# Keys evicted, transposed and multiplied with the first memory layer in each step, in place of a weight product made once

## What was changed

`wkm` and the work that made it are gone. In each step the keys are evicted to `kk` (times 0.5), transposed by TensorE, evicted to `turned_k` (times 2) and multiplied with `mem_w0` in f32. The hidden projection comes later in the step, after the transposes of the output gradient; ScalarE takes its SiLU after that, and `retrieve_x` comes earlier. In the first stage the weighted keys are made from `kk` in place of from PSUM. The combination writes the bank of the values, and VectorE adds its result after the last scan. At the start the values' weights are loaded second, and the first tokens through ScalarE's queue.

```diff
-        wkm = [sb(f"wkm_{half}", KD * DI, F32R) for half in ("high", "low")]
+        turned_k = sb("turned_k", GW)
@@ sync
             for k in range(KD):
                 sp.dma_start(keys_raw[0][:, k, :], in_rows[:, k, 0:GW]).then_inc(k_in[k], 16)
-            sp.dma_start(sg[:, :], store_g).then_inc(sg_in, 16)
-            window_in(0, 0, 1)
-            sp.dma_start(w01[:, 0:DH], mem_w0).then_inc(w0_in, 16)
-            window_in(1, 1, PRE)
+            values_in(0)
...
@@ scalar
+            window_in(0, 0, 1)
+            act.dma_start(sg[:, :], store_g).then_inc(sg_in, 16)
+            window_in(1, 1, PRE)
+            act.dma_start(w01[:, 0:DH], mem_w0).then_inc(w0_in, 16)
...
             def keys(n):
                 act.wait_ge(pe_k, n + 1)
+                if 2 <= n < 2 + EARLY:
+                    act.wait_ge(pool_kw, 2 * (n - 1))
+                nc.scalar.activation(kk[n % 2][:, :], b_mix[:, :], ACT.Copy, scale=0.5).then_inc(act_k, 1)
+
+            def keys_columns(n):
+                act.wait_ge(pe_kT, n + 1)
+                nc.scalar.activation(turned_k[:, :], b_T[:, :], ACT.Copy, scale=2.0).then_inc(act_kT, 1)
+
+            def weighted_keys(n, s):
+                act.wait_ge(act_k, n + 1)
...
+                    ins = nc.scalar.activation(kk_w[n % 3][:, s, hs], kk[n % 2][:, hs], ACT.Copy,
+                                               scale=tw_v[:, i, s, hg * HPG + h:hg * HPG + h + 1])
+                ins.then_inc(act_kw, 1)
...
             for n in range(N0, STEPS):
...
                 if n < LAST:
-                    silu(n + 1)
+                    keys(n + 1)
+                else:
+                    queries(r)
                 if (n, 0) in TURNS:
                     turn((n, 0))
                 if n < LAST:
-                    keys(n + 1)
-                else:
-                    queries(r)
+                    keys_columns(n + 1)
                 act.wait_ge(pe_dpT, n + 1)
                 nc.scalar.activation(turned[:, :], b_T[:, :], ACT.Copy).then_inc(act_dpT, 1)
+                if r >= 1:
+                    retrieve_x(r - 1)
                 if n in QUANTISED_AT:
                     square_weights(QUANTISED_AT[n])
                 if n < LAST:
+                    silu(n + 1)
                     one_more(n + 1)
-                if r >= 1:
-                    retrieve_x(r - 1)
@@ vector
                 scan(n, hg, 0, (0,))
                 if r >= 1:
                     retrieve_norm(r - 1)
-                if n < LAST:
+                if n in X_AT and n < LAST:
                     go(tokens)
+                    retrieve_low(r - 1)
                 scan(n, hg, 0, (1,))
-                if r >= 1:
+                if r >= 1 and not (n in X_AT and n < LAST):
                     retrieve_low(r - 1)
                 scan(n, hg, 1, (0,))
+                scan(n, hg, 1, (1,))
                 if r >= 1:
                     residual(r - 1)
-                scan(n, hg, 1, (1,))
@@ tensor
+            def keys_columns(n):
+                pe.wait_ge(act_k, n + 1)
+                transpose_heads(kk[n % 2]).then_inc(pe_kT, 1)
+
             def h1(n):
...
-                project(b_h1, n, wkm_v, group_of(n) * GW).then_inc(pe_h1, 1)
+                pe.wait_ge(act_kT, n + 1)
+                for h in range(HPG):
+                    hs = slice(h * DH, (h + 1) * DH)
+                    ins = mm(b_h1[:, hs], turned_k[:, hs], w01[:, 0:DH], start=True, stop=True)
+                ins.then_inc(pe_h1, 1)
...
-                        ins = mm(b_mix[:, 0:D], vT[x][:, h * DH:(h + 1) * DH], wc_v[y][:, (r % HG) * HPG + h, :],
+                        ins = mm(b_vals[:, 0:D], vT[x][:, h * DH:(h + 1) * DH], wc_v[y][:, (r % HG) * HPG + h, :],
...
             for n in range(N0):
...
-                h1(n + 1)
+                keys_columns(n + 1)
                 if n == 0:
                     for t in range(PRE, PRE + OWN // 2):
                         logits(t)
-
-                    pe.wait_ge(yT_set, XT)
-                    pe.wait_ge(k_last_in, 16)
-                    for k in range(KD):
-                        turned_keys(1, k)
...
+                if n >= 1:
+                    gradient_sums(n - 1, 0)
                 pe.wait_ge(dve_dp, n + 1)
+                pe.wait_ge(act_kT, n + 2)
                 transpose_heads(dp[n % 2]).then_inc(pe_dpT, 1)
+                h1(n + 1)
...
-                    for k in range(KD):
-                        hidden_weights(1, k)
...
             for n in range(N0, STEPS):
...
                 if n < LAST:
-                    h1(n + 1)
+                    keys(n + 1)
+                else:
+                    queries(n)
                 pe.wait_ge(act_a1T, n + 1)
...
                 prediction()
...
+                if n < LAST:
+                    keys_columns(n + 1)
+                if r >= 1:
+                    pe.wait_ge(dve_m, 8 * r)
+                    retrieve_x(r - 1)
+                pe.wait_ge(dve_dp, n + 1)
+                if n < LAST:
+                    pe.wait_ge(act_kT, n + 2)
                 transpose_heads(dp[n % 2]).then_inc(pe_dpT, 1)
-                if r >= 1:
-                    retrieve_x(r - 1)
+                if n < LAST:
+                    h1(n + 1)
```

More of the change, by code:

```diff
@@ L79, in titans_attention_then_fp4_ffn @@
         wkv_v = [w[:, :].rearrange("p (k n) -> p k n", k=KD) for w in wkv]
-        wkm = [sb(f"wkm_{half}", KD * DI, F32R) for half in ("high", "low")]
-        wkm_v = [w[:, :].rearrange("p (k n) -> p k n", k=KD) for w in wkm]
         wc = [sb(f"wc_{half}", H * D, F32R) for half in ("high", "low")]
@@ L199, in titans_attention_then_fp4_ffn @@
         own_logits = b_logits[:, T * BY_TILE * H:T * BY_TILE * H + OWN * H]
-        prep_bank = [[bank[0], bank[2]], [bank[5], bank[6]]]
         dW_bank = [[bank[6], bank[7]], [bank[0], bank[4]]]
         sum_bank = [[bank[4], bank[5]], [bank[6], bank[7]]]
-        gate_bank, up_bank, b_down = [bank[6], bank[0]], [bank[7], bank[1]], [bank[5], bank[3]]
+        gate_bank, up_bank, b_down = [bank[6], bank[0]], [bank[7], bank[1]], [b_mix, b_vals]
         hT_bank = [bank[4], b_T]
@@ L222, in titans_attention_then_fp4_ffn @@
             sem(n) for n in ("sg_set", "k_high", "v_high", "k_low", "v_low", "wq_scaled", "gam_set", "wc_high", "wc_low"))
-        prep_pe, wkT_set, wkm_pe, wkm_high, wkm_low, w1T_pe, w1T_set = (
-            sem(n) for n in ("prep_pe", "wkT_set", "wkm_pe", "wkm_high", "wkm_low", "w1T_pe", "w1T_set"))
+        w1T_pe, w1T_set = sem("w1T_pe"), sem("w1T_set")
+        pe_kT, act_kT, act_kw = sem("pe_kT"), sem("act_kT"), sem("act_kw")
         wl_set, logits_pe, logits_out, sums_pe, sums_out, gate_act, gate_set, lr_act, lr_set = (
@@ L303, in turn_bank @@
         def turn_bank(key):
-            return b_mix if key[0] == "end" else b_T
+            return {("end", OWN - 2): b_mix, ("end", OWN - 1): b_vals}.get(key, b_T)
         def turn_jobs(key):
@@ L331, in _ @@
                 sp.dma_start(wsm_v[:, :, j, :], w.rearrange("(k p) h -> p k h", p=P)).then_inc(small_in, 16)
-            values_in(0)
             sp.dma_start(w01[:, DH:2 * DH], mem_w1).then_inc(w1_in, 16)
-            window_in(2, PRE, T)
+            sp.dma_start(xw[:, PRE:T, :], window[PRE * P:T * P, :].rearrange("(t p) d -> p t d", p=P)).then_inc(x_in[2], 16)
             sp.dma_start(xw[0:YB - S, T, :], window[S:YB, :]).then_inc(x_in[2], 16)
@@ L345, in _ @@
             sp.dma_start(wq_v, w_q.rearrange("(k p) n -> p k n", p=P)).then_inc(q_in, 16)
-            sp.wait_ge(prep_pe, HG * KD)
             sp.wait_ge(k_low, HG * KD)
@@ L442, in _ @@
                 if n == 0:
-                    pool.wait_ge(weights_set, 6)
+                    pool.wait_ge(weights_set, 4)
                 if n < EARLY:
@@ L451, in _ @@
                     pool.wait_ge(pe_sums, n - 1)
+                pool.wait_ge(act_a1, n + 1)
                 weighted(a1_w[n % 2], a1[n % 2][:, :], n, pool_aw)
@@ L473, in _, with window_in @@
         def _(act):
+            def window_in(g, t0, t1):
+                act.dma_start(xw[:, t0:t1, :], window[t0 * P:t1 * P, :].rearrange("(t p) d -> p t d", p=P)).then_inc(x_in[g], 16)
+            window_in(0, 0, 1)
+            act.dma_start(sg[:, :], store_g).then_inc(sg_in, 16)
+            window_in(1, 1, PRE)
+            act.dma_start(w01[:, 0:DH], mem_w0).then_inc(w0_in, 16)
             act.wait_ge(const_set, 2)
@@ L559, in keys @@
                 act.wait_ge(pe_k, n + 1)
-                if n < EARLY or n >= N0:
-                    nc.scalar.activation(kk[n % 2][:, :], b_mix[:, :], ACT.Copy, scale=0.5).then_inc(act_k, 1)
-                    return
-                i, hg = tile_of(n), group_of(n)
[L564 to L569, removed]
+                if 2 <= n < 2 + EARLY:
[6 more added lines that the diff above has]
+                act.wait_ge(act_k, n + 1)
+                i, hg = tile_of(n), group_of(n)
+                for h in range(HPG):
```

(114 more changed lines are left out.)

26 lines of the change are left out of this document (removed).

## What the kernel has to compute

```python
keys, values = split(rmsnorm(seq, store_norm_g) @ w_kv)      # 8 heads of 128
pred  = silu(keys @ mem_w0) @ mem_w1
loss  = sum(mean((pred - values) ** 2, -1) * lr)             # per chunk of 64
g0, g1 = grad(loss)                                          # of mem_w0, mem_w1
momentum = scan(mom_gate, -g);  updates = scan(1 - decay, momentum)
vals = silu(q @ (mem_w0 + updates0)) @ (mem_w1 + updates1)   # per chunk
out  = (rmsnorm(vals) * gamma * gate) @ w_combine
x = layernorm(x + out);  x = layernorm(x + ffn_fp4(x))
```

## Baseline

| what | before |
|---|---|
| median of three runs | 297.03 us (296.75 to 297.6) |
| the profiled execution, its time | 296.9 us |
| its span on the slowest core | 295.1 us |
| TensorE matmul busy | 275.4 us (93%) |
| VectorE busy | 233.4 us (79%) |
| ScalarE busy | 128.4 us (44%) |
| GpSimd busy | 106.9 us (36%) |
| granted TensorE clock, mean of each core | 0.989 to 0.999 |

### Profiler output for the unedited kernel

How to read it: one execution, slowest core, us unless ns; L and a number is a source line. 1 busy time by engine, 2 the same in 40 slices (tenths; PEclk the granted TensorE clock), 3 DMA queues, 4 the chain that set the end, 5 groups by cost and what they waited for, 6 DMA issues and landing times.

```text
span 295.1 us, 5455 instructions; the slowest of 8 cores (293.1 to 295.1 us)
## 1 busy us (share of the span) xinstructions
PE 275.4 (93%) x2057; PEld 239.6 (81%) x2057; DVE 233.4 (79%) x518; ACT 128.4 (44%) x322; POOL 106.9 (36%) x135
## 2 busy tenths in 40 slices
PE   7989989999999999989999999999899998898973
PEld 6778879988998999769899988989789876576661
DVE  2467998779759782898879798987939779899983
ACT  4566365684466143334352525335253332533420
POOL 3460955225415201062607435452425444110112
PEclk9999999999999999999999999999999999999999
DMA  5899300000000000000000000000000000000001
GB/s 153 206 321 302 114 18 1 2 0 2 0 2 0 0 3 1 2 0 2 0 2 1 2 0 2 0 0 2 3 0 2 0 3 0 0 3 0 0 18 53
DMA packets 8249, 9.03 MB, mean 31 GB/s; under 512 B 1888, under 2 KB 6688, under 8 KB 8224
## 3 DMA queue, kind: packets, MB, share of 16 engines
q1 hardware_dynamic: 8224, 8.69, 10.1%
HBM read 8.17 MB, written 0.52 MB: 29 GB/s over the span
## 4 chain that ended last, share of the span: by engine, by line
PE 61%; DVE 27%; issue 5%; DMA 3%; SPq 2%; ACT 1%; POOL 1%; POOLq 0%; DVEq 0%
PE bank L1233 17%; PE bank L1296 9%; PE bank L1260 5%; PE bank L1266 4%; PE bank L1272 4%; PE bank L1363 4%; PE bank L1329 4%; PE bank L1317 4%; DMA W<-L_attn_w_kv 3%; PE bank L1351 3%; PE bank L1337 2%; PE bank L1309 2%; DVE U L1010 2%; DVE yT L950 1%; DVE h_max L933 1%
## 5 line engine op out<-in xcount | busy, mean ns | idle before, releaser
L433 POOL TENSOR_TENSOR W<-U,w 128x512 f32<-128x512 f32 x32 | 41.3, 1291 | 36.1 <-DVE U L1010 36.0
L1010 DVE SCALAR_TENSOR_TENSOR U<-U,gates,mom 128x256 f32<-128x256 f32 x64 | 31.9, 538 | 0.0
L1233 PE MATMUL bank<-wkv_high,cur_high 128*128 128x512 f32 x64 | 28.1, 439 | 0.9 <-DVE wkv_low L789 0.4
L997 DVE SCALAR_TENSOR_TENSOR mom<-mom,gates,bank 128x256 f32<-128x256 f32 x64 | 27.6, 473 | 1.5 <-PE bank L1363 1.5
L1233 PE MATMUL bank<-wkv_high,cur_low 128*128 128x512 f32 x64 | 25.3, 395 | 0.0
L1233 PE MATMUL bank<-wkv_low,cur_high 128*128 128x512 f32 x64 | 25.2, 395 | 0.0
L413 POOL TENSOR_TENSOR vrs<-vss,neghalf 128x4 f32<-128x4 f32 x8 | 8.3, 1037 | 44.4 <-DVE vss L892 44.4
L397 POOL CAST cur_high<-yT 128x256 fp32r<-128x256 f32 x11 | 6.0, 545 | 41.0 <-PE bank L1233 28.3
L1380 PE MATMUL bank<-wgu,raw_gate 128*128 128x320 f32 (+1 forms) x64 | 20.5, 462 | 0.0
L1266 PE MATMUL bank<-w,turned 128*128 128x128 f32 x128 | 17.3, 278 | 0.0
L1272 PE MATMUL bank<-w1T,turned 128*128 128x128 f32 x128 | 17.3, 278 | 0.0
(11 more groups left out here) (200 smaller groups left out, 732.9 us busy)
## 6 DMA issues: line engine op xcount, KB each, us to landing
W<-L_attn_w_kv SPq DMA_DIRECT2D x2, 512.0 KB, 8.3
mom<-L_attn_w_combine SPq DMA_DIRECT2D x1, 1024.0 KB, 13.2
wq<-L_attn_w_q SPq DMA_DIRECT2D x1, 1024.0 KB, 14.5
raw_down<-L_ffn_w_down SPq DMA_DIRECT2D x1, 704.0 KB, 10.6
raw_gate<-L_ffn_w_gate SPq DMA_DIRECT2D x1, 640.0 KB, 8.1
raw_up<-L_ffn_w_up SPq DMA_DIRECT2D x1, 640.0 KB, 8.0
W<-L_attn_w_kv SPq DMA_DIRECT2D x2, 256.0 KB, 3.3
wgu<-window SPq DMA_DIRECT2D x1, 512.0 KB, 6.3
```

The lines of the kernel that those rows point to most:

```text
L433: nc.gpsimd.tensor_tensor(W_v[:, h:h + 2, c, :], u, w01[:, None, :].broadcast_to([P, 2, 2 * DH]), ALU.add).then_inc(pool_W, 1)
L997: nc.vector.scalar_tensor_tensor(out=mom_v[:, h, :], in0=mom_v[:, h, :], scalar=gates_v[:, h, chunk:chunk + 1], in1=dW_bank[pair][c][:, e ...
L1010: nc.vector.scalar_tensor_tensor(out=u_new, in0=u_old, scalar=gates_v[:, H + h, chunk:chunk + 1], in1=mom_v[:, h, :], op0=ALU.mult, op1=AL ...
L1233: ins = mm(dst[:, :], cur_v[load % 2][x][:, k, :], w[y][:, k, c0:c0 + GW], start=(k == 0 and j == 0), stop=(stop and k == KD - 1 and j == ...
```

## Measured

The kernel now needs 3.3% more time.

The kernel got slower: 306.75 us median of four runs (306.36 to 307.66) against 296.89 us (296.69 to 297.6), a ratio of 1.033 with a 95% interval of 1.030 to 1.036. The profiled execution took 306.91 us; its slowest core spans 305.1 us. Ratios and their intervals leave out executions in the chip's slow state, in which cores fall far behind at a lower clock, and the medians take them in, so the two can differ.

What follows compares the result with a forecast made beforehand. TensorE was taken to set the pace, with VectorE nearly level in the second stage. Gains of 1.8 + 1.4 + 1.6 + 1.5 less 3.5 gave 2.8 us gained, so 294.2 us, range 289.5 to 299.

Steps and rivals of the forecast that it cites:

- 0.3 us saved in each step of the first stage, 0.2 in the second: TensorE's hidden projection: new form 1.30 us against 1.75 us; 1.8 us saved over six steps, 1.4 us over seven.
- 1.6 us in step 0: Step 0, second head group's weight product gone: 1.6 us gained, not TensorE's 2.7, as VectorE ends last.
- 1.5 us gained at the start: Start: values' weights and tokens arrive earlier, two evictions go, keys, transposes and products follow each other; about 1.5 us gained.
- 3.5 us lost in the second stage by the late slope: Second stage: VectorE's slope comes 0.5 to 0.7 us later, behind product and eviction; about 3.5 us lost over seven steps.
- 1.4 us of gain: Second stage: the new form of the hidden projection saves TensorE 0.2 us in each of seven steps.
- The way to the other side: Late slope costs 1.1 us in each of eight second-stage steps and the start gives nothing: 301 us.

## Review

### Why the prediction was wrong

I foretold 294.2 us, faster; it is 306.75. **The main cause is the order in which the new four-step way to the hidden layer was threaded into the engines' lists and the first loads: it puts waits in front of TensorE that weren't there, and after several of them TensorE goes on at the lower clock.** With the old order of loads, one square moved ahead, step 7's evictions turned and one wait filled with idle transposes, and the new way left in, the spans' median fell from about 304 to 298 us (294.7 before), so the new way itself is not what costs most of it. The time fell less, to 303.74 us, as single cores still fell to the lower clock.

- *0.3 us saved in each step of the first stage, 0.2 in the second, as the new way takes TensorE less time than the old projection.* This failed first. I took one step's 1.75 us for the old projection, which ended in a gap; the others show 1.48. The new form takes 1.36 us, and the neighbours of the f32 matmuls grew by as much. Steps 2 to 6 together: 52.60 us before, 52.41 after.
- *1.6 us in step 0, because VectorE's low part of the weight product goes.* VectorE does set the end there, as foretold, but the wait was the wrong one: TensorE stands first for the hidden gradient of step 0, which VectorE took at 35.12 us on core 0 before, ahead of the low part at 37.58. So that gradient came no sooner. Step 0 did get 1.7 us shorter, as TensorE had less to do and reached the same wait earlier, and step 1 got 2.8 to 3.4 us longer. Of that, 0.8 to 1.5 us are the clock: TensorE waited 1.7 to 2.3 us and, on core 0, went on with starts 0.42 us apart, and with 22 idle transposes in that wait the step fell to 14.2 to 14.3 us. The rest is the wait itself. With the clock held, steps 0 and 1 together take 27.76 us, and 27.54 before: nothing gained.
- *1.5 us gained at the start, as loads come earlier.* No row stood behind this size, and it went the wrong way: 1.7 to 4.3 us lost on a core. The store gains, for which VectorE waits, were there at 8.11 us in place of 6.64 on core 0, behind more bytes. With the old order of loads the first step opened 1.5 to 1.9 us sooner by the median of the cores. The four operations in a row cost about 2 us besides: with those loads TensorE took 11.0 us from its first projection to that opening, where it took 8.9 before, and only 0.9 us of it came back, as that projection now starts earlier.
- *3.5 us lost in the second stage by the late slope.* The size came near by luck (3.4 us net, where I had set 1.4 us of gain against it and so foretold 2.1); the mechanism was wrong. The slope's waits for ScalarE come to 0.7 us in the whole stage. What was late was a square that ScalarE now takes behind two evictions and that VectorE's hidden gradient stands behind; moved ahead, the two steps that show it best went from 17.67 and 17.36 to 16.89 and 16.51 us, the times of before, and 2.1 of the 3.4 us came back on core 0. The way to the other side that I had named, 301 us, rested on the same late slope.
- *Step 7*, for which I had no term: on ScalarE a square and four weighted keys stood ahead of the transposed keys, and TensorE waited 1.06 us for them. With the order turned, its 15.27 us went back to 14.01.

Open: some 2 to 4 us on a core remain with all of it mended. The trace of core 0 puts them at the start (1 us), in step 8 (0.7 us, where TensorE waits 0.78 us for the eviction of the transposed keys with nothing to fill it), in step 14 (0.8 us) and in step 12 (17.78 us, 15.96 before, with a wait of 1.04 us for GpSimd's sum of weights), while steps 11 and 13 each got a microsecond shorter; no run took these apart.

### What to carry to other kernels

When a product made once is exchanged for a chain in each step, count first what the chain's links wait behind on the engines that run them: here an eviction placed before a square cost 2.1 us, where the matmuls saved 0.2 us in five steps. Size a term from the common step, not from the one row at hand. And work taken from TensorE where another engine sets the end turns into waiting, which can cost more than it saved when the clock falls: here step 0 gave 1.7 us and step 1 took 2.8 to 3.4.

### What the hardware showed that I had not expected

The clock falls on each core for itself. In the changed kernel cores 1 to 7 show a granted clock of 0.50, the lower of the two levels (1.2 of 2.4 GHz), within 8 to 15 us, and all eight within 38 to 44 us, the first time after TensorE had stood still for 3.7 to 5.5 us, the second after 1.7 to 2.3 us. Windows of 2 us of core 0 of the changed kernel (their length; PE, PEld, DVE, ACT and POOL busy; PEclk, DMA share, GB/s):

```profile
38.00:40.00 2.00, 0.19 (x2) 0.00 (x0) 2.00 (x4) 0.60 (x1) 1.92 (x3) 1.00 0.18 44
40.00:42.00 2.00, 1.55 (x4) 1.29 (x5) 1.90 (x6) 0.00 (x0) 2.00 (x2) 0.69 0.73 222
42.00:44.00 2.00, 2.00 (x9) 1.73 (x8) 1.44 (x3) 0.60 (x1) 0.71 (x2) 0.50 0.00 0
```

The price is paid by the work after the wait: six matmuls from 40.45 to 42.93, 2.48 us, where they take 1.49 otherwise. The Trainium skill has it so in "TensorE: Matmul & The Clock Gate", under "Loop structure matters more than you think": the matmul behind a long wait is the one that runs cold. A wait of this length is neither enough nor needed: on 11 of 40 cores of five executions without anything to fill it the pace behind it stayed at 0.23 us, and in the kernel with four orders mended core 1 fell before 30 us with no wait over 0.87 us ahead of it in that step. On core 0 the clock column stays at 1.00 from 12 to 16 us though starts are 0.43 us apart there, so the pace of the matmuls is the safer witness.

And because eight cores can fall at eight places, a mend that shortens a step on every core may hardly move the time: the 22 idle transposes in the wait of step 1 took 0.8 us or more from that step on all eight cores, and 0.4 us from the program.
